# Target attention: keys with one batch per partition instead of a quarter of one, and the softmax on one partition

## The chip, the cores and the metric

One core of one Trainium2 chip runs the kernel. The metric is device time in microseconds of one execution; the figure of before is the median of three runs.

## The reference, cut to what matters

There are 2048 batches with 200 items of 64 numbers each, as keys and as values, all fp32.

```python
scaler = jnp.float32(D) ** 0.5                                # D = 64
q = target_key @ W_target.T                                   # (2048, 64)
k = jnp.einsum('bld,ed->ble', item_keys, W_item)              # (2048, 200, 64)
v = jnp.einsum('bld,ed->ble', item_values, W_value)
scores = jnp.einsum('bd,bld->bl', q, k) / scaler
scores = scores + -100000000.0 * (1.0 - mask.astype(scores.dtype))
w = jax.nn.softmax(scores, axis=1)
return jnp.einsum('bl,bld->bd', w, v)
```

The kernel never forms k or v. It multiplies the two weight matrices into one, so that a query of 64 numbers can be multiplied with the raw keys, and it projects the mixed raw values with the value weights at the end. Keys and values are 104.9 MB each and are read once.

## The kernel before, in words

The work goes in 16 rounds of 128 batches. A round has four tiles of 32 batches. In a tile each batch lies on four neighbouring partitions, 50 items on each, for keys and for values alike, so that each load of 1600 KB is 128 contiguous runs of 12,800 bytes. There are four key buffers and four value buffers.

**SP (L134 to L165)** issues nearly all loads on one queue, in the order key tile (three ahead), value tile, key tile, value tile. A key load waits until the tile that had its buffer has been summed (L138), a value load until the products of the tile a round earlier are done (L150). SP waits in order: a load that may not start yet holds up every later one. The last value tile comes in three pieces (L153). Keys j = 3 of the last round are the last keys; four value tiles follow them.

**POOL (L185, L195, L205)** multiplies the first 12 of each tile's 50 items by the query, spreads the weights of a tile into block-diagonal form (`spread`, each weight times the indicator `own` of its batch, 1600 numbers per partition), and spreads the sums of the weights.

**DVE (L257 to L288)** multiplies the other 38 items by the query, which it reads in PSUM, and sums over the 64 numbers (L262). Every two tiles it does a softmax step: scale and mask (L272), then the maximum of each batch, which lies on four partitions and therefore takes a reduction, a 32x32 transpose, a reduction and a transpose back (L277 to L286). At the very end it spreads one tile in POOL's place (L294) and takes the last reciprocal (L244).

**ACT** takes exponentials (L357, with the sum of each partition), copies the queries (L325), replicates the targets fourfold (L318), casts the mask (L330), evacuates the products (L383) and scales and stores a round's output (L373, L375).

**PE** moves the mask of a round onto the partitions of the tiles with 16 products (`place_mask`, L433), makes the queries (L413), multiplies spread weights by values, 50 matmuls per tile (L477, each shown as two instructions, so 100 per tile), folds the four column groups (L486), adds up the denominators (L493) and projects (L498). A later tile's products stand behind an earlier one's on its queue.

Of the kernel before, what the change touches and what calls it, by code (L numbers as in the profile page):

```python
# [5 lines left out]
def target_attention(nc, target, keys, values, mask, w_target, w_item, w_value, out):  # L6
    fp32 = mybir.dt.float32
    int32 = mybir.dt.int32
    ALU = mybir.AluOpType
# [5 lines left out]

    PARTS = 4
    TB = P // PARTS
    LI = L // PARTS

    RT, ST, GR = 4, 2, 2  # L20
    ROUNDS = B // (TB * RT)
    LEAD = 3

    PI = 12

    PIECES = [(0, 24), (24, 40), (40, 50)]

    COLS = 4
    SQ = 32
# [4 lines left out]

    keys_v = keys.rearrange("b (o i) d -> (b o) (i d)", o=PARTS).rearrange("(c p) x -> c p x", p=P)
    values_v = values.rearrange("b (o i) d -> (b o) (i d)", o=PARTS).rearrange("(c p) x -> c p x", p=P)
    mask_v = mask.rearrange("(r b) x -> b r x", b=P)

    HEAD = 4
    REST = ROUNDS - HEAD  # L40
    target_head = target[0:P * HEAD, :].rearrange("(p x) d -> p x d", x=HEAD)
    target_rest = target[P * HEAD:, :].rearrange("(p x) d -> p x d", x=REST)
    out_v = out.rearrange("(r b) d -> r b d", b=P)

    ctx = ExitStack()
    with ctx:
# [6 lines left out]
        def sem(name):  # L53
            return ctx.enter_context(nc.semaphore(name))

        key_sb = [sb(f"key{j}", [P, LI, D]) for j in range(RT)]
        value_sb = [sb(f"value{j}", [P, LI * D]) for j in range(RT)]
        mask_raw = sb("mask_raw", [P, ROUNDS, L], int32)
        mask_f = sb("mask_f", [P, L])
        place = sb("place", [P, RT, PARTS, P])  # L60
        query_sb = sb("query_sb", [P, GR, ST * D])
        dots = sb("dots", [P, GR, ST * LI])
        scores = sb("scores", [P, GR, ST, LI])
        peak = sb("peak", [P, GR, SQ])
        peak_t = sb("peak_t", [P, GR, SQ])
        batch_peak = sb("batch_peak", [P, GR, SQ // PARTS])
        shift = sb("shift", [P, GR, SQ])
        weights = sb("weights", [P, GR, ST, LI])
        weight_sum = sb("weight_sum", [P, GR, ST])
        spread = sb("spread", [P, RT, LI, TB])  # L70
        sum_spread = sb("sum_spread", [P, RT, TB])
        recip = sb("recip", [P, 1])
        crossed = sb("crossed", [P, 2, D])
        mixed = sb("mixed", [D, P])
        out_sb = sb("out_sb", [P, D])
        target_sb = sb("target_sb", [P, ROUNDS, D])
        target_t = sb("target_t", [D, ROUNDS * P])
        target_rep = sb("target_rep", [D, GR, ST * TB, PARTS])
        wt_sb = sb("wt_sb", [D, D])
        wi_sb = sb("wi_sb", [D, D])  # L80
# [5 lines left out]
        ones = sb("ones", [P, 1])  # L86
        fold = sb("fold", [P, TB])

        query = [ps("query0"), ps("query1")]
        cross = [ps("cross0"), ps("cross1")]  # L90
        mixed_ps, denom_ps, out_ps = ps("mixed_ps"), ps("denom_ps"), ps("out_ps")
        mask_ps = ps("mask_ps")

        keys_in = [sem(f"keys_in{j}") for j in range(RT)]
        values_in = [sem(f"values_in{j}") for j in range(RT)]
        pieces_in = [sem(f"pieces_in{n}") for n in range(len(PIECES))]
        mask_in, mask_rest_in, weights_in, wv_in, target_in, target_rest_in = (
            sem("mask_in"), sem("mask_rest_in"), sem("weights_in"), sem("wv_in"), sem("target_in"),
            sem("target_rest_in"))
        ident_zero, ident_ready = sem("ident_zero"), sem("ident_ready")  # L100
        place_zero, place_ready = sem("place_zero"), sem("place_ready")
        mask_cast, mask_placed = sem("mask_cast"), sem("mask_placed")
        own_ready, fold_ready, peak_clear, ones_set = (
            sem("own_ready"), sem("fold_ready"), sem("peak_clear"), sem("ones_set"))
# [3 lines left out]
        target_spread = sem("target_spread")  # L108
        query_ready = sem("query_ready")
        query_copied = sem("query_copied")  # L110
        multiplied, first_multiplied, summed = sem("multiplied"), sem("first_multiplied"), sem("summed")
        masked, peaked, turned, grouped, shift_ready = (
            sem("masked"), sem("peaked"), sem("turned"), sem("grouped"), sem("shift_ready"))
        exps_ready = sem("exps_ready")
        spread_ready, sums_spread = sem("spread_ready"), sem("sums_spread")

        vector_spread = sem("vector_spread")
        denom_ready, recip_ready = sem("denom_ready"), sem("recip_ready")
        cross_ready, cross_copied, picked = sem("cross_ready"), sem("cross_copied"), sem("picked")
        mixed_copied, out_ready, out_stored = sem("mixed_copied"), sem("out_ready"), sem("out_stored")  # L120

        out_copied = sem("out_copied")
# [3 lines left out]
        def rounds(engine, body):  # L126
            body(0, first=True, left=2)
            with engine.Fori(1, ROUNDS - 2) as r:
                body(r, first=False, left=2)
            body(ROUNDS - 2, first=False, left=1)  # L130
            body(ROUNDS - 1, first=False, left=0)

        @block.sync
        def _(sp):  # L134
            def load_keys(r, j, first):

                if not first:
                    sp.wait_ge(summed, RT * (r - 1) + j + 1)  # L138
                sp.dma_start(key_sb[j][:, :, :].rearrange("p i d -> p (i d)"),
                             keys_v[RT * r + j]).then_inc(keys_in[j], 16)  # L140

            def body(r, first, left):
                for j in range(RT):
                    if j + LEAD < RT:
                        load_keys(r, j + LEAD, first)
                    elif left:
                        load_keys(r + 1, j + LEAD - RT, False)

                    if not first:
                        sp.wait_ge(cross_ready, RT * (r - 1) + j + 1)  # L150
                    if left == 0 and j == RT - 1:
                        for n, (i0, i1) in enumerate(PIECES):
                            sp.dma_start(value_sb[j][:, i0 * D:i1 * D],  # L153
                                         values_v[RT * r + j, :, i0 * D:i1 * D]).then_inc(pieces_in[n], 16)
                    else:
                        sp.dma_start(value_sb[j][:, :], values_v[RT * r + j]).then_inc(values_in[j], 16)

            load_keys(0, 0, True)
            sp.dma_start(mask_raw[:, 0, :], mask_v[:, 0, :]).then_inc(mask_in, 16)
            load_keys(0, 1, True)  # L160
            sp.dma_start(target_sb[:, HEAD:, :], target_rest).then_inc(target_rest_in, 16)
            sp.dma_start(wv_sb[:, :], w_value).then_inc(wv_in, 16)
            load_keys(0, 2, True)
            sp.dma_start(mask_raw[:, 1:, :], mask_v[:, 1:, :]).then_inc(mask_rest_in, 16)
            rounds(sp, body)  # L165

        @block.gpsimd
        def _(pool):
# [3 lines left out]
                                    base=0, pattern=[[-1, P]], channel_multiplier=1).then_inc(ident_ready, 1)  # L172

            nc.gpsimd.memset(place[:, :, :, :], 0.0).then_inc(place_zero, 1)
            pool.wait_ge(place_zero, 1)
            nc.gpsimd.affine_select(out=place[:, :, :, :], in_=place[:, :, :, :], compare_op=ALU.not_equal,
                                    fill=1.0, base=0, pattern=[[-PARTS * TB, RT], [1, PARTS], [-1, P]],
                                    channel_multiplier=PARTS).then_inc(place_ready, 1)

            def multiply(r, j):  # L180
                k, h = j // ST, j % ST
                pool.wait_ge(keys_in[j], 16 * (r + 1))
                if h == 0:
                    pool.wait_ge(query_copied, GR * r + k + 1)
                nc.gpsimd.tensor_tensor(  # L185
                    key_sb[j][:, 0:PI, :], key_sb[j][:, 0:PI, :],
                    query_sb[:, k, h * D:(h + 1) * D].unsqueeze(1).to_broadcast([P, PI, D]),
                    ALU.mult).then_inc(first_multiplied, 1)

            def spread_weights(r, j, first):  # L190
                k, h = j // ST, j % ST
                pool.wait_ge(exps_ready, RT * r + j + 1)
                if not first:
                    pool.wait_ge(cross_ready, RT * (r - 1) + j + 1)
                nc.gpsimd.tensor_tensor(  # L195
                    spread[:, j, :, :], weights[:, k, h, :].unsqueeze(2).to_broadcast([P, LI, TB]),
                    own[:, :].unsqueeze(1).to_broadcast([P, LI, TB]), ALU.mult).then_inc(spread_ready, 1)
                spread_sums(r, j, first)

            def spread_sums(r, j, first):  # L200
                k, h = j // ST, j % ST
                if h == ST - 1:
                    if not first:
                        pool.wait_ge(denom_ready, r)
                    nc.gpsimd.tensor_tensor(  # L205
# [5 lines left out]
            def body(r, first, left):  # L211
# [8 lines left out]
                if left:  # L220
                    multiply(r + 1, 1)
# [323 lines left out]
```

## Time and profile before

| | us |
|---|---|
| median of 3 runs (512.57 to 513.53) | 513.35 |
| the profiled execution's own time | 512.68 |
| its span, first to last instruction | 510.9 |
| DVE busy | 434.4 (85%) |
| PE busy | 326.1 (64%) |
| POOL busy | 309.2 (61%) |
| ACT busy | 73.1 (14%) |

Times in the trace count from the start of the span. 212.72 MB are moved in it. The busy times are unions over the whole span; what limits a stretch has to be read from the waits in it.

### The profile page before, as it was taken

How to read it: one execution, taken by the hardware profiler on the slowest of the kernel's cores; microseconds unless marked ns; L12 is line 12 of the kernel's file. 1: busy time of each engine (PE TensorE's matmuls, PEld its weight loads, DVE VectorE, ACT ScalarE, POOL GpSimd, SP SyncE). 2: the span in 40 equal slices, each digit the busy share in tenths (PEclk: the TensorE clock that was granted, in tenths of full speed). 3: DMA queues.
4: the chain of work that ended last, by engine and by line, in shares of the span. 5: the costliest groups of instructions: out<-in, count | busy, mean ns of one | idle time of the engine just before them, and what ended most of it. 6: DMA issues, size and time to landing. Idle time of an engine off the chain costs nothing.

```text
span 510.9 us, 16841 instructions
## 1 busy us (share of the span) xinstructions
PE 326.1 (64%) x7251; PEld 299.0 (59%) x7251; DVE 434.4 (85%) x310; ACT 73.1 (14%) x311; POOL 309.2 (61%) x167
## 2 busy tenths in 40 slices
PE   1936559485666758577495655757576395755756
PEld 0836559385655747477384645757466384654645
DVE  0899999988888988888988889988889888889781
ACT  2221111110111110111110111110111110111101
POOL 3476755755755755755755756756656656656553
PEclk9966665665655656555665655657576665766669
DMA  8999999999999999999999999999999999999994
GB/s 326 395 424 424 426 421 424 426 427 428 426 428 426 428 426 428 427 427 426 428 423 430 428 426 427 426 428 425 430 426 428 427 424 430 427 427 423 425 423 166
DMA packets 23649, 212.72 MB, mean 416 GB/s; under 512 B 4688, under 2 KB 6864, under 8 KB 7376
## 3 DMA queue, kind: packets, MB, share of 16 engines
q1 hardware_dynamic: 21024, 211.77, 98.4%
q10 hardware_dynamic: 2608, 0.69, 0.6%
q8 instruction: 14, 0.23, 0.2%
q14 instruction: 3, 0.02, 0.0%
HBM read 211.93 MB, written 0.52 MB: 416 GB/s over the span
## 4 chain that ended last, share of the span: by engine, by line
DMA 54%; DVE 26%; issue 9%; POOL 6%; PE 4%; ACT 1%; SPq 0%; ACTq 0%; DVEq 0%; POOLq 0%
DMA key<-in_r_item_keys 52%; DVE dots L262 13%; DVE key L257 11%; POOL spread L195 4%; PE cross L477 3%; POOL key L185 2%; DMA wi_sb<-in_L_rec_W_item 2%; PE mixed_ps L486 0%; DVE scores L272 0%; DVE peak L277 0%; DVE peak_t L280 0%; DVE batch_peak L282 0%; PE query L413 0%; ACT target_t L313 0%; PE cross L422 0%
## 5 line engine op out<-in xcount | busy, mean ns | idle before, releaser
L477 PE MATMUL cross<-value,spread 128*32 128x64 f32 x6400 | 184.3, 304 | 149.3 <-issue 89.2
L477 PEld LDWEIGHTS cross<-value,spread 128*32 128x32 f32 x6400 | 169.5, 167 | 155.4 <-issue 154.9
L262 DVE TENSOR_REDUCE dots<-key 128x50 f32<-128x3200 f32 x64 | 223.1, 3486 | 2.2
L257 DVE TENSOR_TENSOR key<-key,query 128x2432 f32<-128x2432 f32 x64 | 171.8, 2685 | 55.3 <-DMA key<-in_r_item_keys 41.2
L185 POOL TENSOR_TENSOR key<-key,query_sb 128x768 f32<-128x768 f32 x64 | 116.3, 1818 | 168.2 <-DMA key<-in_r_item_keys 159.2
L195 POOL TENSOR_TENSOR spread<-weights,own 128x1600 f32<-128x1600 f32 x63 | 183.0, 2905 | 25.5 <-ACT weights L357 25.5
L433 PE MATMUL mask_ps<-mask_f,place 128*128 128x50 f32 x512 | 69.0, 298 | 2.8 <-issue 1.7
L433 PEld LDWEIGHTS mask_ps<-mask_f,place 128*128 128x128 f32 x512 | 66.7, 214 | 5.7 <-issue 5.7
L383 ACT COPY crossed<-cross 128x64 f32<-128x64 f32 x64 | 13.6, 212 | 314.0 <-PE cross L477 314.0
L413 PE MATMUL query<-w_query,target_rep 64*128 64x64 f32 x128 | 34.4, 421 | 4.9 <-ACT target_rep L318 3.0
L413 PEld LDWEIGHTS query<-w_query,target_rep 64*128 64x128 f32 x128 | 28.8, 312 | 10.8 <-issue 9.0
L486 PE MATMUL mixed_ps<-fold,crossed 128*64 128x32 f32 x128 | 25.2, 289 | 0.0
L357 ACT ACTIVATE weights<-scores,shift 128x50 f32<-128x50 f32 x64 | 21.0, 330 | 8.6 <-DVE shift L286 8.4
L486 PEld LDWEIGHTS mixed_ps<-fold,crossed 128*64 128x64 f32 x128 | 17.1, 190 | 7.9 <-issue 2.9
L493 PE MATMUL denom_ps<-ones,sum_spread 128*128 128x1 f32 x32 | 8.8, 343 | 15.3 <-POOL sum_spread L205 15.3
L493 PEld LDWEIGHTS denom_ps<-ones,sum_spread 128*128 128x128 f32 x32 | 7.4, 288 | 17.3 <-POOL sum_spread L205 17.1
L373 ACT ACTIVATE out_sb<-out_ps,recip 128x64 f32<-128x64 f32 x16 | 5.0, 314 | 65.4 <-PE out_ps L498 65.2
L318 ACT COPY target_rep<-target_t 64x256 f32 (+1 forms) x32 | 12.7, 403 | 9.4 <-ACT out_sb L373 9.4
L357 ACT ACTIVATION_READ_ACCUMULATOR weights<-scores,shift 128x1 f32 x64 | 12.0, 187 | 0.0
L272 DVE SCALAR_TENSOR_TENSOR scores<-dots,mask_ps 128x100 f32<-128x100 f32 x32 | 8.2, 257 | 2.1 <-DVE dots L262 0.2
L498 PE MATMUL out_ps<-wv_t,mixed 64*128 64x64 f32 x32 | 9.7, 399 | 0.3 <-ACT mixed L365 0.3
L205 POOL TENSOR_TENSOR sum_spread<-weight_sum,own 128x64 f32<-128x64 f32 x32 | 9.4, 295 | 0.0
(33 smaller groups left out, 76.1 us busy)
## 6 DMA issues: line engine op xcount, KB each, us to landing
key<-in_r_item_keys SPq DMA_DIRECT2D x64, 1600.0 KB, 24.3
value<-in_r_item_values SPq DMA_DIRECT2D x63, 1600.0 KB, 27.4
mask_raw<-in_r_mask SPq DMA_DIRECT2D x1, 1500.0 KB, 18.1
value<-in_r_item_values SPq DMA_DIRECT2D x1, 768.0 KB, 14.1
out<-out_sb ACTq DMA_DIRECT2D x16, 32.0 KB, 7.8
value<-in_r_item_values SPq DMA_DIRECT2D x1, 512.0 KB, 14.9
target_sb<-in_r_target_key SPq DMA_DIRECT2D x1, 384.0 KB, 11.7
value<-in_r_item_values SPq DMA_DIRECT2D x1, 320.0 KB, 15.3
```

Source lines behind the costliest of these rows:

```text
L185: nc.gpsimd.tensor_tensor(key_sb[j][:, 0:PI, :], key_sb[j][:, 0:PI, :], query_sb[:, k, h * D:(h + 1) * D].unsqueeze(1).to_broadcast([P, PI ...
L195: nc.gpsimd.tensor_tensor(spread[:, j, :, :], weights[:, k, h, :].unsqueeze(2).to_broadcast([P, LI, TB]), own[:, :].unsqueeze(1).to_broadc ...
L257: nc.vector.tensor_tensor(key_sb[j][:, PI:, :], key_sb[j][:, PI:, :], q.unsqueeze(1).to_broadcast([P, LI - PI, D]), ALU.mult).then_inc(mul ...
L262: nc.vector.tensor_reduce(out=dots[:, k, h * LI:(h + 1) * LI], in_=key_sb[j][:, :, :], axis=AX.X, op=ALU.add).then_inc(summed, 1)
L318: nc.scalar.copy(target_rep[:, k, :, :], cols.unsqueeze(2).to_broadcast([D, ST * TB, PARTS])).then_inc(target_spread, 1)
L357: nc.scalar.activation(weights[:, k, t, :], scores[:, k, t, :], ACT.Exp, bias=shift[:, k, t:t + 1], scale=1.0, accum_out=weight_sum[:, k, ...
L383: nc.scalar.copy(crossed[:, j % 2, :], cross[j % 2][:, 0:D]).then_inc(cross_copied, 1)
L413: last = nc.tensor.matmul(query[k][:, t * D:(t + 1) * D], target_rep[:, k, t * TB:(t + 1) * TB, :].rearrange("d b o -> d (b o)"), w_query[ ...
L433: last = nc.tensor.matmul(mask_ps[:, t * LI:(t + 1) * LI], place[:, t, x, :], mask_f[:, x * LI:(x + 1) * LI], start=(x == 0), stop=(x == P ...
L477: last = nc.tensor.matmul(cross[j % 2][q:q + TB, 0:D], spread[:, j, i, :], value_sb[j][:, i * D:(i + 1) * D], start=(i < COLS), stop=(i >= ...
L486: nc.tensor.matmul(mixed_ps[0:D, j * TB:(j + 1) * TB], crossed[:, j % 2, :], fold[:, :], start=True, stop=True).then_inc(picked, 1)
L493: nc.tensor.matmul(denom_ps[:, 0:1], sum_spread[:, :, :].rearrange("p t m -> p (t m)"), ones[:, :], start=True, stop=True).then_inc(denom_ ...
```

## The change

Keys and the softmax are laid out anew; values are not. A round is still 128 batches, in the order of the input. Its keys lie with one batch on each partition, in two chunks of 100 items: a key load is 3200 KB in 128 runs of 25,600 bytes, and there are two key buffers of that size instead of four of half of it. POOL multiplies 30 of a chunk's 100 items, DVE 70. The query is no longer replicated, the mask is not moved by products, and the maximum of a batch is one reduction on one partition. The exponentials of each group of 32 batches go into a buffer that was cleared once, so that four products with indicator matrices (`place`) move them to four partitions per batch; ACT copies the result to `weights`, from which POOL spreads the four tiles as before. In the last round POOL spreads tiles 0 and 1 and DVE tiles 2 and 3. Denominators are the sums that the exponentials leave, on the right partition already. All of this is done once a round, not twice. The targets are read in runs of 256 bytes (before: 1024 and 3072), the first key chunk in four pieces, and the mask in one load.

The diff, cut to its core:

```diff
-    RT, ST, GR = 4, 2, 2
-    LEAD = 3
-    PI = 12
+    CHUNKS = 2
+    CI = L // CHUNKS
+    PI = 30
-    keys_v = keys.rearrange("b (o i) d -> (b o) (i d)", o=PARTS).rearrange("(c p) x -> c p x", p=P)
+    keys_v = keys.rearrange("(r q) (c i) d -> r c q (i d)", r=ROUNDS, c=CHUNKS)
+    target_v = target.rearrange("(r q) d -> q r d", r=ROUNDS)
...
+            load_keys(0, 1, True)
+            sp.dma_start(mask_raw[:, :, :], mask_v).then_inc(mask_in, 16)
+            sp.dma_start(wv_sb[:, :], w_value).then_inc(wv_in, 16)
+            sp.dma_start(target_sb[:, HEAD:, :], target_v[:, HEAD:, :]).then_inc(target_rest_in, 16)
+            load_values(0, 0, True)
+            load_values(0, 1, True)
+            load_keys(1, 0, False)
+            load_values(0, 2, True)
+            load_values(0, 3, True)
+            load_keys(1, 1, False)
+            with sp.Fori(1, ROUNDS - 1) as r:
+                for c in range(CHUNKS):
+                    load_keys(r + 1, c, False)
+                    load_values(r, 2 * c, False)
+                    load_values(r, 2 * c + 1, False)
...
+            def body(r, first):                       # POOL
+                pool.wait_ge(keys_in[0], 16 * (r + 1))
+                multiply(r + 1, 0)
+                for t in range(RT - 1):
+                    spread_weights(r, t, first)
+                pool.wait_ge(keys_in[1], 16 * (r + 2))
+                multiply(r + 1, 1)
+                spread_weights(r, RT - 1, first)
...
+            def softmax(r):                           # DVE
+                nc.vector.scalar_tensor_tensor(out=scores[:, :], in0=dots[:, :], scalar=SCALE, in1=mask_f[:, :],
+                                               op0=ALU.mult, op1=ALU.add).then_inc(masked, 1)
+                nc.vector.tensor_reduce(out=shift[:, :], in_=scores[:, :], axis=AX.X, op=ALU.max,
+                                        negate=True).then_inc(shift_ready, 1)
...
+            invert(ROUNDS - 1)
+            for t in (2, 3):
+                dve.wait_ge(weights_ready, ROUNDS + 1)
+                dve.wait_ge(cross_ready, RT * (ROUNDS - 2) + t + 1)
+                nc.vector.tensor_tensor(
+                    spread[:, t, :, :], weights[:, t, :].unsqueeze(2).to_broadcast([P, LI, TB]),
+                    own[:, :].unsqueeze(1).to_broadcast([P, LI, TB]), ALU.mult).then_inc(vector_spread, 1)
...
+            def exps(r, first):                       # ACT
+                for t in range(RT):
+                    p0, p1 = t * TB, (t + 1) * TB
+                    nc.scalar.activation(exps_sb[p0:p1, :, t, :],
+                                         scores[p0:p1, :].rearrange("p (x i) -> p x i", x=PARTS), ACT.Exp,
+                                         bias=shift[p0:p1, 0:1], scale=1.0,
+                                         accum_out=weight_sum[p0:p1, 0:1]).then_inc(exps_ready, 1)
...
+            def place_weights(r):                     # PE
+                pe.wait_ge(exps_ready, RT * (r + 1))
+                pe.wait_ge(weights_ready, r + 1)
+                for x in range(PARTS):
+                    last = nc.tensor.matmul(placed_ps[:, 0:RT * LI], place[:, x, :],
+                                            exps_sb[:, x, :, :].rearrange("p t i -> p (t i)"), start=(x == 0),
+                                            stop=(x == PARTS - 1))
+                last.then_inc(placed, 1)
...
+            def body(r, left):                        # PE
+                place_weights(r)
+                cross_products(r, 0, left == 0)
+                cross_products(r, 1, left == 0)
+                pick(r, 0)
+                cross_products(r, 2, left == 0)
+                pick(r, 1)
+                if left == 2:
+                    pe.wait_ge(multiplied, CHUNKS * (r + 2))
+                    make_query(r + 2)
+                cross_products(r, 3, left == 0)
+                pick(r, 2)
+                pick(r, 3)
+                project(r)
```

After the loop SP issues the value tiles of the last round, the fourth in three pieces. ACT does in a round: evacuate tiles 0 to 3, copy the mix, the exponentials of the next round, store the output, copy the next round's weights, cast a mask.

## Rows read from the trace of the kernel before

**Rows 1.** The page: DMA share in 40 slices, then the two hardware queues.
```profile
DMA  8999999999999999999999999999999999999994
...
q1 hardware_dynamic: 21024, 211.77, 98.4%
q10 hardware_dynamic: 2608, 0.69, 0.6%
```
**Rows 2.** Stretches: us, PE, PEld, DVE, ACT, POOL busy (instructions), granted clock, DMA share, GB/s.
```profile
100.00:131.00 31.00, 20.54 (x452) 18.96 (x452) 27.28 (x20) 4.24 (x19) 19.36 (x11) 0.56 1.01 426
480.00:490.00 10.00, 5.67 (x190) 5.26 (x182) 7.43 (x8) 0.86 (x5) 4.65 (x2) 0.50 1.01 425
...
500.00:511.00 11.00, 6.70 (x273) 5.74 (x263) 0.97 (x2) 1.53 (x6) 3.79 (x2) 0.97 0.32 121
```
**Rows 3.** The chain of waits that ended last, by engine.
```profile
DMA 54%; DVE 26%; issue 9%; POOL 6%; PE 4%; ACT 1%; SPq 0%; ACTq 0%; DVEq 0%; POOLq 0%
```
**Rows 4.** Groups by line and form: busy us, mean ns | idle before, by releaser.
```profile
L262 DVE TENSOR_REDUCE dots<-key 128x50 f32<-128x3200 f32 x64 | 223.1, 3486 | 2.2
...
L257 DVE TENSOR_TENSOR key<-key,query 128x2432 f32<-128x2432 f32 x64 | 171.8, 2685 | 55.3 <-DMA key<-in_r_item_keys 41.2 <-ACT query_sb L325 12.1 <-issue 0.4
L185 POOL TENSOR_TENSOR key<-key,query_sb 128x768 f32<-128x768 f32 x64 | 116.3, 1818 | 168.2 <-DMA key<-in_r_item_keys 159.2 <-ACT query_sb L325 8.8 <-issue 0.2
...
L383 ACT COPY crossed<-cross 128x64 f32<-128x64 f32 x64 | 13.6, 212 | 314.0 <-PE cross L477 314.0
...
L277 DVE TENSOR_REDUCE peak<-scores 128x2 f32<-128x100 f32 x32 | 8.2, 257 | 1.3 <-DVE scores L272 0.2
...
L330 ACT ACTIVATE mask_f<-mask_raw 128x200 f32 x13 | 4.8, 367 | 0.0
```
**Rows 5.** The last rounds in order of time: start, us, what [idle before].
```profile
490.90 2.69 DVE L257 TENSOR_TENSOR key<-key,query 128x2432 f32<-128x2432 f32 x1 [1.48 <-DMA key<-in_r_item_keys]
...
492.73 2.88 POOL L195 TENSOR_TENSOR spread<-weights,own 128x1600 f32<-128x1600 f32 x1
...
494.79 2.99 PE L477 MATMUL cross<-value,spread 128*32 128x64 f32 x100 [4.39 <-issue]
...
498.51 0.34 ACT L357 ACTIVATE weights<-scores,shift 128x50 f32<-128x50 f32 x1
...
498.97 1.82 DVE L294 TENSOR_TENSOR spread<-weights,own 128x1600 f32<-128x1600 f32 x1 [0.50 <-ACT weights L357]
...
499.34 4.20 POOL L195 TENSOR_TENSOR spread<-weights,own 128x1600 f32<-128x1600 f32 x1 [3.48 <-ACT weights L357]
...
502.74 1.65 PE L477 MATMUL cross<-value,spread 128*32 128x64 f32 x100
...
505.74 1.42 PE L477 MATMUL cross<-value,spread 128*32 128x64 f32 x82 [0.67 <-issue]
507.09 0.30 PEld L493 LDWEIGHTS denom_ps<-ones,sum_spread 128*128 128x128 f32 x2
...
508.98 0.34 ACTq L375 DMA_DIRECT2D out<-out_sb  x1
```
**Rows 6.** Two groups of products in order of time: the first targets, a mask.
```profile
9.95 1.06 PE L422 MATMUL cross<-ident,target_sb 128*64 128x128 f32 x4
...
411.50 3.96 PE L433 MATMUL mask_ps<-mask_f,place 128*128 128x50 f32 x32
```

More of the change, by code:

```diff
@@ L126, in rounds @@
[L126 to L131, printed above, removed]
+        masked, shift_ready = sem("masked"), sem("shift_ready")
+        exps_ready, placed = sem("exps_ready"), sem("placed")
+        spread_ready, vector_spread = sem("spread_ready"), sem("vector_spread")
+        recip_ready = sem("recip_ready")
@@ L142, in body @@
[L142 to L156, printed above, removed]
@@ new lines, in copy_weights, with evacuate @@
+            def copy_weights(r, first):
+                act.wait_ge(placed, r + 1)
+                if not first:
+                    act.wait_ge(spread_ready, RT * r)
+                nc.scalar.copy(weights[:, :, :].rearrange("p t i -> p (t i)"),
+                               placed_ps[:, 0:RT * LI]).then_inc(weights_ready, 1)
+            def evacuate(r, t, first):
+                act.wait_ge(cross_ready, RT * r + t + 1)
+                if not (first and t < 2):
+                    act.wait_ge(picked, RT * r + t - 1)
+                nc.scalar.copy(crossed[:, t % 2, :], cross[t % 2][:, 0:D]).then_inc(cross_copied, 1)
@@ new lines, in body @@
+                store_out(r, first)
+                if left:
+                    copy_weights(r + 1, False)
+                if left == 2:
+                    cast_mask(r + 2, raw_mask(r + 2), False)
+            act.wait_ge(folded, 1)
+            nc.scalar.copy(w_query[:, :], mixed_ps[0:D, 0:D]).then_inc(folded_copied, 1)
+            copy_target(0)
+            act.wait_ge(target_copied, 1)
+            stage_target(0, target_t[:, 0:P], True)
+            copy_query(0, True)
+            act.wait_ge(mask_in, 16)
@@ L407, in _ @@
         def _(pe):
-            def make_query(r, k, first):
-                pe.wait_ge(target_spread, GR * r + k + 1)
-                if not first:
-                    pe.wait_ge(multiplied, RT * (r - 1) + ST * (k + 1))
-                for t in range(ST):
-                    last = nc.tensor.matmul(query[k][:, t * D:(t + 1) * D],
-                                            target_rep[:, k, t * TB:(t + 1) * TB, :].rearrange("d b o -> d (b o)"),
-                                            w_query[:, :], start=True, stop=True)
-                last.then_inc(query_ready, 1)
```

511 lines of the change are left out of this document (209 added, 302 removed).

## The prediction

> **What bounds the kernel now.** I read the slices and the queues first. The 16 DMA engines are busy nine tenths or more in 38 of 40 slices, and SP's queue alone holds 98.4% of their time [rows 1]. A middle stretch says the same: 426 GB/s at a DMA share of 1.01, while DVE is busy 27.3 of 31 us and POOL 19.4 [rows 2]. The chain of waits gives DMA the largest part, DVE a quarter [rows 3]. In the groups DVE's multiply stood idle 41 us for keys, POOL's 159 us, and ACT 314 us for products [rows 4]. So the stream of loads runs dry nowhere, and the end is set by its length plus what remains after it. Two questions are left: does the change shorten the stream, or make a hole in it; and how much work is left once the last loads land?
>
> In the end of the trace, the last key tile lands at 490.90, four value tiles before the end of the stream; both halves of the softmax step follow, two spreads run side by side, and the last products end at 507.16 (505.74 plus 1.42) behind the last value piece. The span ends at 510.9 [rows 5].
>
> **The stream.** Bytes stay the same. A value tile or half a key chunk is 1.638 MB, at 426 GB/s [rows 2] 3.84 us. For the packets I solve the two queues for a time per packet and per byte: 98.4% of 16 x 510.9 us is 8044 us for 21,024 packets and 211.77 MB, 0.6% is 49 us for 2608 and 0.69 MB [rows 1]. That gives 0.037 ns per byte and about 9 ns per packet (7 to 11 within the rounding of 0.6%). Keys go from 8192 packets to 4096: 4096 x 9 / 16 = 2.3 us less. The targets go from 256 to 2048: 1.0 us more. Some 29 fewer loads with 16 completions each save 0.3 us. Sum: 1.6 us less. Bounds: 4 us less (everything about packets twice as dear), 1 us more (key runs that skip 25,600 bytes could be read 1% slower; no row shows such a load). I take the middle, since it comes from this stream.
>
> **Work taken away: nothing gained.** 16 mask products, three quarters of the query products, the fourfold targets, the transposes of the maximum, the spread sums: all run beside the stream, behind waits for DMA [rows 4]. Their cover is the stream itself. A round takes 8 x 3.84 = 30.7 us of it; DVE will need in that time two chunks and a softmax.
>
> **A chunk on DVE.** From 100 elements in 257 ns and 3200 in 3486 [rows 4] an element costs 1.042 ns. The multiply grows from 2432 to 4480 elements: 2.685 + 2.13 = 4.82 us. The sum, 6400: 3.49 + 3.33 = 6.82 us. Together 11.64, twice 23.3, and a softmax of two 200-element operations, 0.36 each: 24.2 us of 30.7. POOL's 1920 elements at most 1.818 x 2.5 = 4.55 us, under DVE's 4.82; with four spreads of 2.88 POOL has 20.6 us. No engine becomes the bound.
>
> **The waits of the queue.** The next load of a key buffer waits for the sum of the chunk that held it: 11.7 us after it landed. In the loop six tiles (value, value, a key chunk of two, value, value: 23.0 us) come between. A store takes 1.9 us from issue (508.98) to the span's end at 510.9 [rows 5], which I take for issue plus landing. Slack: 23.0 - 11.7 - 1.9 = 9.4 us. A value buffer has more: its tile is multiplied within some 10 us of landing and is asked for again after 30. Only the start is tighter: between chunk 0 of round 1 and chunk 0 of round 2 stand two value tiles and one key chunk, 15.4 us, so the slack is 1.8 us, and the same once more for chunk 1. I take no hole; what is missing there would be lost whole.
>
> **The end.** Here the order matters. After the last key chunk come two value tiles of round 14 and four of round 15, six tiles, where four came before. So it lands two tiles earlier, at 490.90 - 7.7 - 1.6 = 481.6. But from there a whole round's chain stands in one line:
> - multiply, sum, scale and mask, maximum: 4.82 + 6.82 + 0.36 + 0.36 + 0.15 between them = 12.5, to 494.1. Before, it was one tile and two tiles' softmax, 7.6 us.
> - four exponentials of 200 elements on 32 partitions. One of 50 elements takes 0.34 [rows 5]; ACT's copies of 64 and 200 elements, 212 and 367 ns [rows 4], make 1.14 ns an element, so 0.51 each: 2.0, with 0.2 for the release, to 496.3.
> - four placing products, eight instructions with 200 columns. 50 columns took 3.96 / 32 = 124 ns, 128 columns 1.06 / 4 = 265 ns [rows 6], on that line 200 take 395 ns: 3.2 us. Bounds: 1.0 (all at the 50-column price) and 4.5. I take the line, 3.3 with the release, to 499.6.
> - ACT's copy of them, 0.5, to 500.1. Output 14 is scaled and stored while PE places.
> - the spreads. POOL has two at 2.88, DVE two at 1.82, ready at the same moment. In the end of before the two engines met in this very pair: POOL's spread took 4.20 instead of 2.88, having begun 1.45 us before DVE's ended [rows 5]. So POOL lost nearly all of the time for which DVE ran, and I add all four: 5.76 + 3.64 + 0.2 = 9.6, to 509.7, when POOL's second is done.
> - The Trainium skill (SBUF — State Buffer, Who interferes with whom) says why: a VectorE instruction with two SBUF inputs and a GpSimd one that reads SBUF exclude each other for a whole instruction. By that rule the sum is the same 9.6; if they merely ran side by side it would be 5.9.
> - PE takes tiles in order, so tiles 1, 2 and 3 follow the second POOL spread. 100 instructions took 2.99 us in a stretch at half the clock (1.2 GHz) and 1.65 in the last, at 0.97 [rows 2, 5]. PE will have stood idle before them, so 2.99 + 1.65 + 1.65 + 0.5 for the picks between: to 516.5.
> - from there as before: 510.9 - 507.16 = 3.7, less 0.3 for the denominators' products that start at 507.09: 3.4, to 519.9.
>
> The stream will have ended about 504, so none of this is hidden. The span grows from 510.9 to 519.9, by 9.0 us. The profiled execution took 512.68, 0.67 under the median; I add the 9.0 to the median of the runs: 522.4.
>
> **Rivals.**
> - *The spreads hardly collide, or in the other order.* Side by side, tile 1 is ready 3.7 us sooner: 518.7. If POOL gets in first and the engines alternate (2.9, 4.7, 7.6, 9.4 us), only tile 3 waits for the last: 520.5. With placing at its lower bound, 2.3 less: 516.4. Against: the spread of 4.20 us [rows 5]. Chance 0.17.
> - *The stream runs dry at the start, or PE stays at half the clock to the end.* The first is 1.8 us of slack at two places; 2 us late at one costs 2. The second is two tiles at 2.99 for 1.65, 2.7 us. 524.4 to 527.1. Chance 0.13.
> - *The other side: the larger key loads really speed up the stream.* The place is the fixed cost of a key packet. The forecast of 9.0 us more is cancelled once the packets save 9.0 beyond their 2.3, so from 11.3 x 16 / 4096 = 44 ns per packet on. At 50 ns keys would save 12.8 instead of 2.3: 522.4 - 10.5 = 511.9. Against: a DMA share of 1.01 leaves no idle time between packets [rows 2], and the two queues give 9 [rows 1]. Chance 0.07, and 0.04 for landing within 0.2%.
> - The Trainium skill (DMA: Bandwidth & Descriptors, Bandwidth and Anatomy of one DMA) has a fixed cost of about 2 us for each DMA, which half as many key loads would halve; loads of 1.6 MB would by its fit move 284 GB/s. The trace has 426, since they overlap, so the rule has no hold here except through that last rival.
> - *The key layout is the same to the DMA engines* (runs split into packets of 12,800 bytes). Then 2.3 us are not gained: 524.7, inside the range.
>
> **How the numbers follow.** The forecast has 0.59. The low end takes the first rival with a slightly faster stream, 516; the high end the second and unsplit bounds, 526.5. About 0.14 lie outside, most of it below. Something like 0.2%, 1 us, is what can be told from no change. Faster 0.07, same 0.04, slower 0.89.
>
> **What would show each step.** Right: DMA share near 1.0 and some 427 GB/s in the middle, key packets of 25,600 bytes; last chunk's multiply at about 481.6; DVE's sum 6.8 us; 18.5 us from the landing to the weights' copy; POOL's first or second spread near 4.7 to 6.5 us; last products end near 516, some 12 us after the last load. DVE idle before chunk 0 of round 2 or SP late there would show the hole. Wrong: a stream that ends before 500, or a last product that waits for a value piece.

## The result, and the profile after

The change makes the kernel slower: 520.67 us (median of 4, 519.42 to 523.21) against 513.44 (median of 4, the three of above and one more), a ratio of 1.0146 with a 95% interval of 1.0119 to 1.0173. The forecast was 522.4, in a range of 516.0 to 526.5. The profiled execution took 519.42, its span is 517.3, 6.4 us longer than before.

The page of the changed kernel, its busy line, the slices of DMA, and the queues:

```profile
PE 241.2 (47%) x6745; PEld 214.5 (41%) x6745; DVE 393.7 (76%) x125; ACT 79.7 (15%) x296; POOL 317.7 (61%) x101
...
DMA  8999999999999999999999999999999999999970
GB/s 353 357 431 435 387 433 425 435 420 430 429 438 426 432 420 428 429 432 435 430 420 428 430 429 437 430 424 425 429 430 432 434 426 429 422 430 430 420 327 6
...
q1 hardware_dynamic: 18624, 211.87, 96.9%
q8 instruction: 10, 0.16, 0.1%
```

DVE is busy 41 us less and PE 85 us less, and the time went up: taking that work away did not shorten the path. SP's queue is busy for 96.9% of the longer span, that is 501.3 us, where it was 98.4% and 502.7 us [rows 1]. The last slice, 13 us wide, moves 6 GB/s: the stream is over and the kernel is not.

Three stretches by the view of windows (columns as in rows 2): the middle before the change and after it, and the start after it.

```profile
100.00:460.00 360.00, 236.99 (x5318) 218.63 (x5318) 315.69 (x220) 49.33 (x220) 223.10 (x117) 0.59 1.01 427
100.00:460.00 360.00, 175.31 (x5038) 157.67 (x5038) 285.24 (x82) 54.46 (x208) 235.98 (x72) 0.71 1.01 429
56.00:60.00 4.00, 3.34 (x106) 3.10 (x109) 1.90 (x1) 0.21 (x1) 1.86 (x1) 0.50 0.96 352
```

The middle runs at 429 GB/s where it ran at 427 before. Near 57 us there is a hole: 352 GB/s for 4 us, (429 - 352) x 4 / 429 = 0.7 us lost.

The groups of the new shapes (columns as in rows 4):

```profile
L180 POOL TENSOR_TENSOR key<-key,query_sb 128x1920 f32<-128x1920 f32 x32 | 136.8, 4274 | 169.3 <-DMA key<-in_r_item_keys 159.8 <-ACT query_sb L302 9.5
...
L243 DVE TENSOR_TENSOR key<-key,query 128x4480 f32<-128x4480 f32 x32 | 154.2, 4820 | 99.7 <-DMA key<-in_r_item_keys 91.1 <-ACT query_sb L302 8.4
...
L248 DVE TENSOR_REDUCE dots<-key 128x100 f32<-128x6400 f32 x32 | 218.2, 6820 | 3.3 <-POOL key L180 2.3
```

And the end, in order of time (columns as in rows 5):

```profile
480.43 4.82 DVE L243 TENSOR_TENSOR key<-key,query 128x4480 f32<-128x4480 f32 x1 [4.27 <-DMA key<-in_r_item_keys]
...
491.21 0.42 PE L462 MATMUL cross<-value,spread 128*32 128x64 f32 x13 [1.41 <-issue]
...
492.54 0.36 DVE L257 TENSOR_REDUCE shift<-scores 128x1 f32<-128x200 f32 x1
...
492.94 0.46 ACT L317 ACTIVATE exps_sb<-scores,shift 32x200 f32<-32x200 f32 x1 [0.40 <-DVE shift L257]
...
495.27 2.86 PE L442 MATMUL placed_ps<-exps_sb,place 128*128 128x200 f32 x8 [2.18 <-ACT exps_sb L317]
...
498.16 0.33 ACT L327 COPY weights<-placed_ps 128x200 f32<-128x200 f32 x1 [2.61 <-PE placed_ps L442]
498.52 6.25 DVE L277 TENSOR_TENSOR spread<-weights,own 128x1600 f32<-128x1600 f32 x2 [2.70 <-ACT weights L327]
498.56 8.94 POOL L190 TENSOR_TENSOR spread<-weights,own 128x1600 f32<-128x1600 f32 x2 [10.98 <-ACT weights L327]
...
503.14 2.86 PE L462 MATMUL cross<-value,spread 128*32 128x64 f32 x100 [5.01 <-POOL spread L190]
...
507.56 1.65 PE L462 MATMUL cross<-value,spread 128*32 128x64 f32 x100 [1.57 <-POOL spread L190]
...
509.37 1.65 PE L462 MATMUL cross<-value,spread 128*32 128x64 f32 x100
...
512.63 0.97 PE L462 MATMUL cross<-value,spread 128*32 128x64 f32 x50 [0.48 <-issue]
```

Read it downwards: from the last key chunk (480.43) to the weights (498.5) each line waits for the one before it. Then two spreads on POOL take 8.94 us for 5.8 us of work, two on DVE 6.25 for 3.65, tile 1 begins at 507.56 and the last products end at 513.6. PE runs tile 0 (503.14) while POOL still spreads for tile 1. The stream ended near 503. Before, products ended at 507.16, 1.3 us behind the last packet of the loads (505.8).

### The profile page after: what moved, and what is told of

Same layout as the page of the kernel before. It is cut to its first block, busy times and chain, and to the rows that moved or that the text cites. A ratio compares the mean times of both kernels' runs of the same rounds, so it can differ in the third digit from the quotient of the medians.

```text
span 517.3 us, 15466 instructions
## 1 busy us (share of the span) xinstructions
PE 241.2 (47%) x6745; PEld 214.5 (41%) x6745; DVE 393.7 (76%) x125; ACT 79.7 (15%) x296; POOL 317.7 (61%) x101
## 3 DMA queue, kind: packets, MB, share of 16 engines
q1 hardware_dynamic: 18624, 211.87, 96.9%
## 4 chain that ended last, share of the span: by engine, by line
DMA 49%; DVE 34%; issue 7%; POOL 5%; PE 2%; POOLq 1%; ACT 1%; SPq 0%; ACTq 0%; DVEq 0%
DMA key<-in_r_item_keys 48%; DVE dots L248 20%; DVE key L243 14%; POOL spread L190 4%; DMA target_sb<-in_r_target_key 1%; POOL key L180 1%; PE cross L462 1%; POOLq L49 1%; PE placed_ps L442 1%; ACT exps_sb L317 0%; DVE scores L254 0%; SPq L131 0%; PE mixed_ps L471 0%; PE query L412 0%; DVEq L242 0%
## 5 line engine op out<-in xcount | busy, mean ns | idle before, releaser
L180 POOL TENSOR_TENSOR key<-key,query_sb 128x1920 f32<-128x1920 f32 x32 | 136.8, 4274 | 169.3 <-DMA key<-in_r_item_keys 159.8
L462 PE MATMUL cross<-value,spread 128*32 128x64 f32 x6400 | 155.3, 277 | 180.0 <-issue 93.7
L243 DVE TENSOR_TENSOR key<-key,query 128x4480 f32<-128x4480 f32 x32 | 154.2, 4820 | 99.7 <-DMA key<-in_r_item_keys 91.1
L462 PEld LDWEIGHTS cross<-value,spread 128*32 128x32 f32 x6400 | 145.7, 149 | 193.4 <-issue 171.8
L248 DVE TENSOR_REDUCE dots<-key 128x100 f32<-128x6400 f32 x32 | 218.2, 6820 | 3.3 <-POOL key L180 2.3
L442 PE MATMUL placed_ps<-exps_sb,place 128*128 128x200 f32 x128 | 47.2, 549 | 58.7 <-ACT exps_sb L317 58.7
L442 PEld LDWEIGHTS placed_ps<-exps_sb,place 128*128 128x128 f32 x128 | 38.6, 318 | 61.0 <-ACT exps_sb L317 61.0
L317 ACT ACTIVATE exps_sb<-scores,shift 32x200 f32<-32x200 f32 x64 | 29.4, 459 | 30.7 <-DVE shift L257 29.5
L412 PE MATMUL query<-w_query,target_r 64*128 64x64 f32 x32 | 10.7, 429 | 5.0 <-DVE key L243 1.9
L317 ACT ACTIVATION_READ_ACCUMULATOR exps_sb<-scores,shift 32x1 f32 x64 | 11.8, 184 | 0.0
```

The source lines that it names most:

```text
L180: nc.gpsimd.tensor_tensor(key_sb[c][:, 0:PI, :], key_sb[c][:, 0:PI, :], query_sb[:, :].unsqueeze(1).to_broadcast([P, PI, D]), ALU.mult).th ...
L243: nc.vector.tensor_tensor(key_sb[c][:, PI:, :], key_sb[c][:, PI:, :], query[:, 0:D].unsqueeze(1).to_broadcast([P, CI - PI, D]), ALU.mult). ...
L248: nc.vector.tensor_reduce(out=dots[:, c * CI:(c + 1) * CI], in_=key_sb[c][:, :, :], axis=AX.X, op=ALU.add).then_inc(summed, 1)
L317: nc.scalar.activation(exps_sb[p0:p1, :, t, :], scores[p0:p1, :].rearrange("p (x i) -> p x i", x=PARTS), ACT.Exp, bias=shift[p0:p1, 0:1], ...
L412: nc.tensor.matmul(query[:, 0:D], target_r[:, :], w_query[:, :], start=True, stop=True).then_inc(query_ready, 1)
L442: last = nc.tensor.matmul(placed_ps[:, 0:RT * LI], place[:, x, :], exps_sb[:, x, :, :].rearrange("p t i -> p (t i)"), start=(x == 0), stop ...
```

## The experiments

All are edits of the changed kernel. Ratios are to the kernel before on the same chip, with 95% intervals; on the three chips used here that kernel took 513.1 to 513.3 us.

**The changed kernel again**, as the measure of the runs that follow.

> The changed kernel itself, so that the edits of this call have it on the same chip. Both theories: some 7 us over the kernel before (520 to 521). The theory that the chain of the last round sets the end wants the time from the last key chunk's multiply to the end of the span at 36 to 37 us, as in the first profile of it (480.4 to 517.3); if the spread between executions (519.4 to 523.2) comes from the stream of loads, the landing of that chunk moves with it, if from the clock of TensorE, the products after it do.

520.13 us (519.2 to 522.04), ratio 1.0142 (1.0122 to 1.0163). In its profile the last chunk is multiplied at 480.69 and the span is 517.8: 37.1 us. The landing moved 0.3 us and the span 0.5 us against the first profile. These two do not tell where the spread of 3 us between executions comes from. The run with another start order, below, shows one source: the same end took 1.9 us more because TensorE's clock rose later. How much of the 3 us that explains stays open.

**DVE's two spreads read PSUM.**

```diff
-                    spread[:, t, :, :], weights[:, t, :].unsqueeze(2).to_broadcast([P, LI, TB]),
+                    spread[:, t, :, :], placed_ps[:, t * LI:(t + 1) * LI].unsqueeze(2).to_broadcast([P, LI, TB]),
```

> DVE reads the weights of tiles 2 and 3 from PSUM, so its spreads have one SBUF input besides PSUM. Theory (DVE's and POOL's spreads exclude each other, and tiles 1 to 3 stand behind POOL's second): POOL's spreads fall from 4.5 us each to 2.9, its second is done 3.1 us sooner, and the span shrinks by about 3 us, to 514. Rival (the spreads are slow for another reason, or tile 2 and 3 are what the end waits for): POOL's spreads stay at 4.5 us and the span at 517.

518.81 us, 1.0103 (1.0088 to 1.0119), span 516.2. The end in order of time:

```profile
498.70 3.56 DVE L277 TENSOR_TENSOR spread<-placed_ps,own 128x1600 f32<-128x1600 f32 x2 [2.88 <-ACT weights L327]
498.75 5.72 POOL L190 TENSOR_TENSOR spread<-weights,own 128x1600 f32<-128x1600 f32 x2 [12.28 <-ACT weights L327]
501.69 5.64 PE L462 MATMUL cross<-value,spread 128*32 128x64 f32 x200 [3.38 <-POOL spread L190]
```

The same work on the same two engines at the same moment now takes 5.72 and 3.56 us instead of 8.94 and 6.25. So the exclusion ends when DVE reads one of its two inputs from PSUM, as the theory said, and POOL's two spreads take 3.2 us less. It does not need both engines on the same `weights`: in the run with another start order, below, it shows between two instructions that share no buffer. The span got only 1.1 to 1.6 us shorter. Two tiles now run back to back in 5.64 us, near the price of half the clock (2.99 each), where tile 1 ran in 1.65 in the changed kernel; and the last tile stood 1.2 us in its middle with no semaphore to wait for (0.5 there). So half of the gain or more was given back on PE.

**DVE spreads all four tiles.**

```diff
-            spread_weights(ROUNDS - 1, 0, False)     # POOL
-            spread_weights(ROUNDS - 1, 1, False)
...
-            for t in (2, 3):                         # DVE
+            for t in range(RT):
...
-                if last_round and t >= 2:            # PE
-                    pe.wait_ge(vector_spread, t - 1)
+                if last_round:
+                    pe.wait_ge(vector_spread, t + 1)
```

> DVE spreads all four tiles of the last round, POOL none. Theory: tile t is ready 1.83 x (t + 1) us after the weights, so the last spread ends 7.3 us after them, not 9.0, and products start at 1.9 instead of 4.6 us; with one tile at half the clock the last products end about 3 us sooner, span 514, at best 512 if the clock rises earlier. Rival (the last value pieces or the picks set the end): no change, 517.

516.23 us, 1.0057 (1.0044 to 1.0070), span 513.3. The four spreads take 7.03 us, 498.84 to 505.9, products begin at 500.72, and the granted clock over 500 to 508 is 1.00 against 0.83 over 503 to 511 in the changed kernel, so a tile costs 1.65 apart from stops of 0.5 and 0.9 us in the last two. It landed between the two forecasts for it (514 and 512). The high clock is not the reward of the early start: the kernel written out in the experiment on instructions has the same four spreads and begins its products as early, and its first two tiles took 5.76 us.

**Last key chunk first, with round 14 reordered.**

```diff
+            load_keys(r + 1, 0, False)               # SP, r = 14
+            load_keys(r + 1, 1, False)
+            for t in range(RT):
+                load_values(r, t, False)
...
+                if left == 1:                        # ACT
+                    exps(r + 1, False)
+                    evacuate(r, 3, first)
+                    copy_weights(r + 1, False)
...
+                if left == 1:                        # PE, ahead of pick(r, 2)
+                    place_weights(r + 1)
```

DVE's last reciprocal also moved behind its two spreads.

> The last key chunk is loaded right behind the first of its round, ahead of four value tiles, and in round 14 ACT takes the exponentials and PE places them before tile 3 of round 14 is folded. Theory (the serial chain from the last chunk sets the end): the chunk is multiplied at 476 (DVE is free of the first chunk then) instead of 480.4, everything behind it is about 4 us earlier, span 513. Rival (the length of the stream sets the end): nothing, since no byte less is loaded, 517.

520.99 us, 1.0144 (1.0124 to 1.0164), span 518.9: nothing gained. My theory's 513 fell, and the rival's "nothing" stood. But not for the rival's reason:

```profile
489.80 0.36 DVE L264 TENSOR_REDUCE shift<-scores 128x1 f32<-128x200 f32 x1
...
490.79 2.57 PE L476 MATMUL cross<-value,spread 128*32 128x64 f32 x87
...
492.40 0.46 ACT L324 ACTIVATE exps_sb<-scores,shift 32x200 f32<-32x200 f32 x1
...
496.46 0.42 PE L476 MATMUL cross<-value,spread 128*32 128x64 f32 x13 [3.10 <-issue]
...
496.82 2.67 PE L456 MATMUL placed_ps<-exps_sb,place 128*128 128x200 f32 x8
```

The maximum was indeed ready 2.7 us earlier and the exponentials by 492.9. Then PE, in the middle of tile 3 of round 14, stood for 3.1 us while it waited for no semaphore, and the placing stood behind it. Between 493.8 and 495.2 the DMA view has this:

```profile
q8 instruction: 1, 0.02, 4.7%
```

That is one packet of 16,384 bytes of the instruction queue, at 494.0 to 495.0; PE went on 1.4 us later. In the changed kernel the same stop is the x13 line above, and its packet ran 488.8 to 489.8, also 1.4 us before PE went on. That made a new theory: in the last two rounds, which are written out behind PE's loop, PE waits for its own instructions. Of the ten packets of this queue in the changed kernel three lie between 54 and 70 us and seven from 475 us on.

**Instructions: two kernels that differ in PE's loop alone.** In both DVE spreads all four tiles and the last value tile is one load; two queries that nobody uses are made, so that all rounds look alike.

```diff
-            with pe.Fori(0, ROUNDS - 2) as r:
-                body(r, 2)
-            body(ROUNDS - 2, 2)
-            body(ROUNDS - 1, 2)
+            with pe.Fori(0, ROUNDS) as r:
+                body(r, 2)
```

> The kernel in which DVE spreads all tiles of the last round, with the last value tile in one load and with the product of a query that nobody uses in each of the last two rounds; PE's last two rounds are still written out behind the loop. Both theories: like the run in which DVE spreads all tiles, 513 to 514 in span, up to 1 us more for the one load.

> The same instructions as its twin, but PE's last two rounds run inside its loop instead of written out behind it. In the traces so far PE stops inside a tile of these two rounds for 0.5 to 3.1 us with no semaphore to wait for, and each time a packet of 16,384 bytes of the instruction queue ends about 1.4 us before it goes on. Theory (PE waits for its own instructions there): no such packet after 100 us, no such stop, and the four last tiles take 4 x 1.65 plus the picks, 1.5 to 2.5 us less than in the twin: span 511.5. Rival (the stops are the clock or missing records): same span as the twin.

Written out: 516.65 us, 1.0066 (1.0052 to 1.0080), span 514.4. In the loop: 515.57, 1.0051 (1.0037 to 1.0064), span 512.6. Tile 3 of round 14, the first two tiles of round 15, the last tile, and the instruction queue, written out:

```profile
487.70 1.91 PE L451 MATMUL cross<-value,spread 128*32 128x64 f32 x85
...
490.76 0.43 PE L451 MATMUL cross<-value,spread 128*32 128x64 f32 x15 [1.15 <-issue]
...
500.01 5.76 PE L451 MATMUL cross<-value,spread 128*32 128x64 f32 x200 [2.27 <-DVE spread L271]
...
508.15 0.86 PE L451 MATMUL cross<-value,spread 128*32 128x64 f32 x45
509.66 0.98 PE L451 MATMUL cross<-value,spread 128*32 128x64 f32 x55 [0.64 <-issue]
```
```profile
q8 instruction: 10, 0.16, 0.1%
```

and in the loop:

```profile
487.71 1.65 PE L451 MATMUL cross<-value,spread 128*32 128x64 f32 x100 [0.41 <-issue]
...
500.28 4.61 PE L451 MATMUL cross<-value,spread 128*32 128x64 f32 x200 [2.46 <-DVE spread L271]
...
507.22 1.65 PE L451 MATMUL cross<-value,spread 128*32 128x64 f32 x100
```
```profile
q8 instruction: 3, 0.05, 0.0%
```

Seven of ten packets are gone, the tiles are whole, and the profiled spans differ by 1.8 us (forecast 1.5 to 2.5). The intervals of the timed runs overlap slightly, and their medians differ by 1.1. The stops and their cause are shown, but they are only half of the 1.8 us. The stop of 1.15 us in round 14 cost nothing, since the exponentials began at 492.37 with it and at 492.45 without. The last tile took 2.5 us with its stop and 1.65 without: 0.85. The other 0.9 are the clock: the first two tiles ended at 505.8 and at 504.9. No run shows whether the loop has a part in that. The Trainium skill (Runtime: NRT & Kernel Launch, Instruction fetch mechanics) describes a refill in blocks of 16 KiB, 256 instructions, "mostly hidden". The block size agrees with the 16,384-byte packets here. Hidden it is not: the longest stop beside the stream of loads was 3.1 us, and after the stream's end the last tile still stopped for 0.5 to 1.2 us.

**Key chunks in two loads each.**

```diff
-                sp.dma_start(key_sb[c][:, :, :].rearrange("p i d -> p (i d)"), keys_v[r, c]).then_inc(keys_in[c], 16)
+                for h in range(2):
+                    sp.dma_start(key_sb[c][:, h * LI:(h + 1) * LI, :].rearrange("p i d -> p (i d)"),
+                                 keys_v[r, c, :, h * LI * D:(h + 1) * LI * D]).then_inc(keys_in[c], 16)
```

DVE and POOL wait for both halves of a chunk.

> Each key chunk comes in two loads of 12,800-byte runs, 8192 key packets as before the change instead of 4096. Theory (9 to 11 ns per packet and nothing else): the stream is some 2.5 us longer, the last key chunk's multiply begins 2 to 3 us later than 480.4 to 480.7, and the span is 2 to 3 us longer, 520. Rival (large runs change nothing, the earlier landing is only the order of the tiles): the multiply begins where it did and the span stays at 517.5. In the middle of the kernel the first wants 426 to 427 GB/s, the second 429.

523.8 us, 1.0209 (1.0195 to 1.0222), span 521.7. The last chunk and the middle:

```profile
482.92 4.82 DVE L245 TENSOR_TENSOR key<-key,query 128x4480 f32<-128x4480 f32 x1 [4.00 <-DMA key<-in_r_item_keys]
```
```profile
100.00:460.00 360.00, 173.02 (x4962) 155.84 (x4966) 283.25 (x82) 54.63 (x209) 236.71 (x72) 0.69 1.01 427
```

It comes 2.2 to 2.5 us later than at 480.43 and 480.69, and the middle is back at 427 GB/s. So the large runs did gain what the packet term said, and only that. The span grew by more, 3.9 us; the chain from the chunk to the end took 38.8 us instead of 37. That part is the clock: tile 1 took 2.99 us and tile 2 took 2.06, where both took 1.65.

**The first key chunk of round 1 ahead of two value tiles.**

```diff
+            load_keys(1, 0, False)
             load_values(0, 0, True)
             load_values(0, 1, True)
-            load_keys(1, 0, False)
```

> Chunk 0 of round 1 is loaded ahead of the first two value tiles, so six tiles instead of four stand between it and chunk 0 of round 2. Theory (the stream has a hole near 57 us, where that load waits for the sum): DVE multiplies chunk 0 of round 1 at 35 instead of 41.6 us, the hole of about 1 us is gone, the last key chunk comes 1 us sooner and the span is 1 us shorter, 516.5. Rival (no hole that costs): no change.

521.49 us, 1.0142 (1.0121 to 1.0163), span 519.7. DVE multiplied that chunk at 38.6 instead of 41.6, and the last chunk came at 480.62, no earlier. The hole near 57 us went (431 GB/s from 52 to 62 us, 393 in the changed kernel), and another took its place (386 GB/s from 70 to 80 us, 426 in the changed kernel). Both theories were imprecise; a better start is not this one.

```profile
33.81 4.23 POOL L180 TENSOR_TENSOR key<-key,query_sb 128x1920 f32<-128x1920 f32 x1 [10.45 <-DMA key<-in_r_item_keys]
...
35.09 3.18 DVE L254 SCALAR_TENSOR_TENSOR scores<-dots,mask_f 128x200 f32<-128x200 f32 x1
...
507.91 2.99 PE L462 MATMUL cross<-value,spread 128*32 128x64 f32 x100 [1.43 <-POOL spread L190]
```

Two more things can be read here. DVE's masking takes 0.37 us as a rule; this one began 1.3 us after a POOL multiply and ended 0.2 us behind it, after 3.18 us. DVE read `dots` and `mask_f`, both in SBUF, and POOL `key` and `query_sb`: the exclusion of the spreads, without a buffer in common. And the end has the code of the changed kernel, but the clock granted from 503 to 511 was 0.50 (1.2 GHz): tile 1 took 2.99 us and tile 2 took 2.25, so that 39.1 us lay between the last chunk and the end where the changed kernel had 36.9 and 37.1.

**The last key chunk first, or last, and nothing else.**

```diff
+            load_keys(r + 1, 0, False)               # SP, r = 14, the first kernel
+            load_keys(r + 1, 1, False)
+            for t in range(RT):
+                load_values(r, t, False)
...
+            load_keys(r + 1, 0, False)               # SP, r = 14, the second kernel
+            for t in range(RT):
+                load_values(r, t, False)
+            load_keys(r + 1, 1, False)
```

> Only the order of SP's loads: the last key chunk right behind the first of its round, ahead of four value tiles. Theory (in round 14 ACT and PE do the exponentials and the placing only after tile 3 of that round, whose values land at 488 in either order, and PE's instructions for that tile arrive near 491): the maximum is ready at 489 to 490 instead of 492.9, but the exponentials still begin near 492.6, so the span stays within 0.5 us of 517.5. Rival (the landing of the last keys alone sets the end): 3 to 4 us less, 513.5.

> Only the order of SP's loads, the other way: the last key chunk behind the four value tiles of round 14 instead of between them, two tiles later. Theory (a serial chain from this chunk sets the end): multiplied at 488.2 instead of 480.5, and the whole of it, 7.7 us, is added: span 525. Rival (the stream or the last values set the end): no change, 517.5, since the same bytes end at the same time.

Last: 529.04 us, 1.0300 (1.0276 to 1.0324), span 527.1. Multiplied at 488.22, 7.5 to 7.8 us later as forecast; the span grew by 9.3 to 9.8. The other 2 us are the clock:

```profile
488.22 4.82 DVE L250 TENSOR_TENSOR key<-key,query 128x4480 f32<-128x4480 f32 x1 [11.16 <-DMA key<-in_r_item_keys]
...
515.50 2.99 PE L469 MATMUL cross<-value,spread 128*32 128x64 f32 x100 [1.43 <-POOL spread L197]
...
518.77 2.00 PE L469 MATMUL cross<-value,spread 128*32 128x64 f32 x100
```
```profile
511.00:519.00 8.00, 6.49 (x213) 6.02 (x217) 1.70 (x1) 0.43 (x2) 4.44 (x2) 0.50 0.01 2
```

The clock granted from 511 to 519 is 0.50 (1.2 GHz), and tile 1 takes 2.99 us and tile 2 takes 2.00 where the changed kernel had 1.65 for each. This run shows the main cause: the same bytes, over near 503 to 505 in both, and a chain that begins 7.7 us later ends at least as much later.

First: 525.13 us, 1.0229 (1.0210 to 1.0248), span 523.3. I had expected no change and got 5.5 to 6 us more:

```profile
489.08 1.28 PE L469 MATMUL cross<-value,spread 128*32 128x64 f32 x38 [1.99 <-issue]
...
495.34 0.49 PE L469 MATMUL cross<-value,spread 128*32 128x64 f32 x13 [2.58 <-issue]
...
496.76 0.46 ACT L324 ACTIVATE exps_sb<-scores,shift 32x200 f32<-32x200 f32 x1
```

With keys first, round 14's values land later, its products bunch up, PE stops for instructions in three of its four tiles, and ACT, which takes the exponentials only after that round's mix, begins them at 496.76, 6.7 us after the maximum was ready (490.05) and 3.8 us later than in the changed kernel. Neither theory had that. The remaining 2 us are again the clock (tile 1 took 2.99 us, tile 2 took 2.20).

**Together.** The loads with the last keys first; exponentials ahead of tile 3 on ACT; folds of a round at the start of the next on PE; PE's loop over all rounds but the first; DVE spreads the last four tiles; the last value tile is one load.

```diff
+            body(0, True)
+            with pe.Fori(1, ROUNDS) as r:
+                body(r)                              # place_weights(r), then close(r - 1)
+            close(ROUNDS - 1)
```

> What the runs so far point to, put together: last key chunk first, exponentials ahead of tile 3 on ACT and placing ahead of the last two folds on PE in every round, PE's last rounds in its loop (the folds of a round at the start of the next), DVE spreads the last four tiles. Theory: the maximum is ready near 489, weights near 494.5 instead of 498, the four spreads by 501.8, and then the last value tile (503, in one load) sets the end: 503 + 0.7 + 1.7 for its products + 3.6 = 509, under the kernel before at 510.9; the time 2 us under before. Rival (something else of the last round holds it, as in the run with the reordered round 14): 512 to 513, no better than the run with all rounds in the loop.

511.64 us (median of 9, 511.19 to 513.63), 0.9974 (0.9959 to 0.9989): faster than both kernels; than the one before by only 0.26%, though its interval excludes no change. Span 509.6. From its end:

```profile
489.98 0.36 DVE L257 TENSOR_REDUCE shift<-scores 128x1 f32<-128x200 f32 x1
...
492.70 2.27 PE L442 MATMUL placed_ps<-exps_sb,place 128*128 128x200 f32 x8 [2.53 <-ACT exps_sb L318]
...
495.37 7.03 DVE L277 TENSOR_TENSOR spread<-weights,own 128x1600 f32<-128x1600 f32 x4 [5.01 <-ACT weights L328]
...
497.43 4.47 PE L458 MATMUL cross<-value,spread 128*32 128x64 f32 x200 [0.80 <-DVE spread L277]
...
504.24 1.65 PE L458 MATMUL cross<-value,spread 128*32 128x64 f32 x100
```

Weights are there at 495.3 instead of 498.5, and from 497.43 on PE works without a wait for loads. The last tile begins at 504.24, 0.9 us behind the last packet of the loads (503.4), straight behind the tile before it. So the chain from the last keys still sets the end, with the stream close behind, and not the stream as the expectation had it: the view of the chain that ended last has no DMA in it from 480 us on. Which of the changes brought what against the kernel with all rounds in the loop (4 us less) no run separates.

## Why the prediction was right, and where it was off

**That the stream would shorten by 1.6 us.** The last key chunk came at 480.43 instead of the forecast 481.6: 1.2 us better. The packet term is borne out by the run with halves (2.2 to 2.5 us for 4096 packets and 31 more loads, forecast 2.3 and some 0.3). The step "I take no hole" failed: the slack of 1.8 us at chunk 0 of round 2 was not enough, and 0.7 us were lost there (DVE was idle for 4.8 us before that chunk, at 58.1). The trace tells more: from 490 us on the queue still moved 4.80 MB, and before the change 5.38 MB, a lead of 1.4 us at 426 GB/s. So the bytes came nearly as the sum had them, with the hole in it; what was better was the moment at which the last key chunk was complete, which I had counted back from 490.90 in whole tiles. Why, no run shows.

**That the work taken away gains nothing.** Right: DVE 41 us and PE 85 us less busy. The durations of the new shapes came out at 4.82, 6.82 and, for POOL, 4.27 us (bound 4.55).

**That a whole round's chain stands behind the last key chunk.** Right, and shown by moving the chunk: 7.7 us later, at least 7.7 us more. Maximum after 12.5 us (12.5 forecast), exponentials 2.3 (2.2), placing 2.86 (3.3 forecast, with the release), weights at 498.5 instead of 500.1.

**That the four spreads exclude each other.** Right: 8.94 us to POOL's second (9.6 forecast), and 5.72 once DVE reads PSUM. This is the rule of the Trainium skill (SBUF — State Buffer, Who interferes with whom) on two SBUF inputs: a DVE input from PSUM ended the exclusion in the row.

**The last products.** The term was too long by 0.7 us, and that is the sum of two misses. Tile 1 took 1.65 and not 2.99: tile 0, for which I had named no cost, ran ahead of it, and the clock had risen when tile 1 began. That it had was chance, since in four other runs with the same end tile 1 did take 2.99. The other way, the last tile took 2.4 us and not 1.65: the forecast had no term for instructions that arrive late, a stop of 0.5 us here and of up to 3.1 in the reordered runs.

Sum: a span of 517.3 instead of 519.9, and 7.2 us more in the median instead of 9.0. The profiled execution was the fastest of its four, so the span shows the growth 0.8 us smaller than the median does. Of the missing 2.6 us in the span, 1.2 are the stream, 0.4 the placing, 0.6 the spreads, 0.7 the last products, less 0.3 from there to the end.

## What to carry to other kernels

In a kernel that its loads bound, count what stands in series behind the last load of each kind, and put the input with the long chain first and the one with the short chain last; here fewer, larger and tidier stages made this chain longer although they took 41 us of work from DVE and 85 from PE. Move a load forward only together with the queues behind it: alone it cost 5.5 us here, some 2 of them through the clock; with ACT's and PE's order, the loop and all spreads on DVE it gave a kernel faster than either. When two engines share a job at the end, see whether they can run at the same time at all: four spreads on one engine (7.0 us) beat two on each of two (8.9).

## What the runs showed that I had not expected

PE's instructions come through the same DMA engines as the data, in packets of 16,384 bytes: 10 such packets in the changed kernel, seven of them once PE has left its loop, and 3 with the last rounds in the loop. The stops of 0.5 to 3.1 us in the middle of a tile are charged to "issue" in the profile. The change did not bring them: the kernel before has 14 such packets and a stop of 0.7 us in its last tile (505.74 in rows 5).

A shorter wait can be worth less than its length. With the spreads freed of each other, PE began 1.5 us earlier but ran two tiles in 5.64 us, mostly at the lower clock. What raises the clock sooner the runs do not show: with all spreads on DVE and products that begin 1.9 us after the weights, the first two tiles took 3.38 us in one kernel, 4.61 and 5.76 in two others.
